# Output normalisation of seven sequences on ScalarE, and small VectorE steps as reductions along the free axis

### Which function is being tuned?

```python
def _layernorm(x, axis=-1, eps=1e-05):
    m = jnp.mean(x, axis=axis, keepdims=True)
    v = jnp.var(x, axis=axis, keepdims=True)
    return (x - m) / jnp.sqrt(v + eps)

# x: (64, 256, 256), ctx_1024: (64, 77, 256)
x = _layernorm(x + _L0_attn_ref(x, L0_attn_Wq, L0_attn_bq, L0_attn_Wk, L0_attn_bk, L0_attn_Wv, L0_attn_bv, L0_attn_Wp, L0_attn_bp), axis=-1)
x = _layernorm(x + _L0_xattn_ref(x, ctx_1024), axis=-1)
x = _layernorm(x + _L0_ffn_ref(x, L0_ffn_weight), axis=-1)
```

### Which lines change?

`least`, `vareps` and `negmean` become reductions along the free axis of one input; for this `rowmax` gets a fourth column, which takes the minimum and is read by GpSimd in place of `negmax`, and `mv` gets a third column that holds eps. The output of sequences 0 to 6 is normalised on ScalarE, with a shift computed on GpSimd; the two halves of sequence 7 stay on VectorE (`norm2_last`). The orders of all five engines are written anew; of these only the ends of three are shown, besides the beginning of the loads. The order of the first loads is changed, and of the idle matmuls that TensorE does (`warm...`), seven (`warmV`) are gone, four are added early (`warmA`) and four late (`warmC`).

```diff
 "tensor":
-        "... h1T*2 xav score*2 warmC "
-        "h2T warmC pT*2 xav*2 ffn warmC h2T*3 warmC*6 ffn*3 ",
+        "... h1T xav h1T "
+        "score*2 h2T warmC pT*2 xav*2 ffn h2T*3 warmC*4 ffn*2 warmC*4 ffn ",
 "scalar":
-        "... norm0 exp h1T_copy exp wfsum norm0 softmax h1T_copy p2T ynT_hi*2 softmax p2T h1T_copy*2 norm1 "
-        "norm0 softmax*2 p2T h2T_hi p2T norm0 norm1 h2T_hi*3 norm1*2 ",
+        "... norm0 exp norm2 exp wfsum h1T_copy exp norm0 softmax h1T_copy p2T ynT_hi norm2 ynT_hi softmax norm2 "
+        "p2T h1T_copy norm1 h1T_copy norm0 softmax*2 p2T h2T_hi p2T norm0 norm1 h2T_hi*3 norm1*2 norm2*2 ",
 "vector":
-        "... z2 stats2*2 aggr2*2 "
-        "norm2*2 z0 stats0 aggr0 y sc ctxc norm2 y ynT rsum ynT sc z1 ... "
-        "stats2*2 aggr2*2 norm2*4 ",
+        "... z2 aggr0 stats2*2 aggr2*2 z0 stats0 aggr0 y ctxc sc y "
+        "rsum ynT*2 sc z1 ... "
+        "z2 aggr1*2 h2T_lo*2 stats2 h2s aggr2 z2 h2T_lo stats2 h2s aggr2 z2*2 stats2*2 aggr2*2 norm2_last*2 ",
 "sync":
-        "load_w load_xT load_bp load_xT load_vecs load_w*4 copy_masks load_xT*2 stk*2 ... "
+        "load_xT load_w*2 load_vecs load_w load_xT copy_masks load_bp load_w*2 load_xT*2 stk*3 ... "
...
-        rowmax = sb("rowmax", [P, 2, 2, 4, 3])
-        negmax = sb("negmax", [P, T, 4, 2])
+        rowmax = sb("rowmax", [P, 2, 2, 4, 4])
...
-        mv = sb("mv", [P, NB, 3, T, 2])
+        mv = sb("mv", [P, NB, 3, T, 3])
...
             def store(n, k):
-                sp.wait_ge(norm_ok[2], upto(n, k))
+                if n < WHOLE:
+                    sp.wait_ge(norm_ok[2], upto(n, k))
+                else:
+                    sp.wait_ge(last_ok, k + 1)
...
-                pool.tensor_copy(hi, negmax[:, :, :, :]).then_inc(neghi_ok, 1)
+                by_block = rowmax[:, g % 2].rearrange("p a j b -> p b j a")[:, 0:4:3]
+                pool.tensor_copy(hi, by_block).then_inc(neghi_ok, 1)
                 pool.wait_ge(neghi_ok, g + 1)
-                pool.tensor_tensor(out=lo, in0=negmax[:, :, :, :], in1=hi, op=ALU.subtract).then_inc(negmax_ok, 1)
+                pool.tensor_tensor(out=lo, in0=by_block, in1=hi, op=ALU.subtract).then_inc(negmax_ok, 1)
...
-                    if ln < 2:
+                    if ln < 2 or n < WHOLE:
                         pool.wait_ge(rstd_ok[ln], upto(n, k))
+                        pool.wait_ge(mean_ok[ln], upto(n, k))
                         pool.tensor_tensor(out=shift[:, b, ln, ts], in0=negmean[:, b, ln, ts], in1=rstd[:, b, ln, ts],
                                            op=ALU.mult).then_inc(shift_ok[ln], inc)
...
+            def normalize_output(n, k):
+                b = n % NB
+                act.wait_ge(shift_ok[2], upto(n, k))
+                for t in range(T):
+                    z = o_sb[:, b, t, :]
+                    last = act.activation(z, z, ACT.Identity, bias=shift[:, b, 2, t:t + 1], scale=rstd[:, b, 2, t:t + 1])
+                last.then_inc(norm_ok[2], 2)
...
+            dve.memset(mv[:, :, :, :, 2:3], EPS).then_inc(vcst, 1)
...
                 if r == 0 and g - 1 > 0:
-                    dve.wait_ge(neg_ok, g - 1)
-                dve.tensor_reduce(rowmax[:, g % 2, r // 2, 2 * (r % 2):2 * (r % 2) + 2, :],
+                    dve.wait_ge(negmax_ok, g - 1)
+                dve.tensor_reduce(rowmax[:, g % 2, r // 2, 2 * (r % 2):2 * (r % 2) + 2, 1:4],
...
-                if g > 0:
-                    dve.wait_ge(negmax_ok, g)
-                by_block = rowmax[:, g % 2].rearrange("p a j b -> p b j a")
-                dve.tensor_tensor(out=negmax[:, :, :, :], in0=by_block[:, 0:3:2], in1=by_block[:, 1:3],
-                                  op=ALU.min).then_inc(neg_ok, 1)
+                by_unit = rowmax[:, g % 2].rearrange("p a j b -> p (a j) b")
+                dve.tensor_reduce(by_unit[:, :, 0], by_unit[:, :, 1:3], axis=AX.X, op=ALU.min).then_inc(neg_ok, 1)
...
-                    last = dve.tensor_scalar(vareps[:, b, ln, ts], mv[:, b, ln, ts, 1], EPS, None, ALU.add)
-                    if ln < 2:
-                        last = dve.tensor_scalar(negmean[:, b, ln, ts], mv[:, b, ln, ts, 0], -1.0, None, ALU.mult)
-                    last.then_inc(var_ok[ln], inc)
+                    dve.tensor_reduce(vareps[:, b, ln, ts], mv[:, b, ln, ts, 1:3], axis=AX.X, op=ALU.add)\
+                        .then_inc(var_ok[ln], inc)
+                    if ln < 2 or n < WHOLE:
+                        dve.tensor_reduce(negmean[:, b, ln, ts], mv[:, b, ln, ts, 0:1], axis=AX.X, op=ALU.max,
+                                          negate=True).then_inc(mean_ok[ln], inc)
...
-            def normalize_output(n, k):
-                b = n % NB
-                dve.wait_ge(rstd_ok[2], upto(n, k))
-                for t in halves(n, k):
-                    z = o_sb[:, b, t, :]
-                    last = dve.tensor_scalar(z, z, mv[:, b, 2, t, 0:1], rstd[:, b, 2, t:t + 1], ALU.subtract, ALU.mult)
-                last.then_inc(norm_ok[2], len(halves(n, k)))
+            def normalize_last(i, k):
+                b = WHOLE % NB
+                dve.wait_ge(rstd_ok[2], upto(WHOLE, k))
+                z = o_sb[:, b, k, :]
+                dve.tensor_scalar(z, z, mv[:, b, 2, k, 0:1], rstd[:, b, 2, k:k + 1], ALU.subtract, ALU.mult)\
+                    .then_inc(last_ok, 1)
```

More of the change, by code:

```diff
@@ L44 @@
 PARTS = {"qk": 2, "kq": 2, "qB": 2, "maxr": 8, "least": 2, "negmax": 2, "mT": 2, "nmT": 2, "exp": 8, "sel": 8, "av": 4, "y": 2,
-         "div": 2, "ynT": 2, "ynT_hi": 2, "ynT_lo": 2, "first_proj": 2, "h2s": 2, "hi": 2, "lo": 2, "stk": 2}
+         "div": 2, "ynT": 2, "ynT_hi": 2, "ynT_lo": 2, "first_proj": 2, "h2s": 2, "hi": 2, "lo": 2, "stk": 2, "norm2_last": 2}
 BY_HALF = ("proj z0 stats0 aggr0 pow0 norm0 h1T h1T_copy score sc softmax rsum pT p2T xav z1 stats1 aggr1 pow1 norm1 "
@@ L51 @@
     "tensor":
[7 rows of a table removed]
-    "scalar":
[L60 to L67, removed]
-        "norm0 softmax*2 p2T h2T_hi p2T norm0 norm1 h2T_hi*3 norm1*2 ",
@@ L69 @@
-    "vector":
-        "xT_lo w_lo*3 maxr*2 abs_part maxr*2 least maxr tern_scale w_lo maxr*2 tern_sign maxr least bias_copy maxr*3 y "
-        "maxr least maxr ynT tern_sign maxr*2 y maxr least tern_join maxr ynT maxr*3 least z0 stats0 maxr aggr0 y "
[4 rows of a table removed]
-        "aggr0 sc maxr y maxr least rsum ynT aggr2 maxr norm2 z1 maxr sc maxr stats1 rsum aggr1 maxr ynT least y maxr "
[4 rows of a table removed]
-    "gpsimd":
-        "xT_lo qB negmax lo qB sel*2 lo negmax sel xT_lo sel*3 lo sel negmax div ynT_lo sel*3 div lo negmax xT_lo bias "
[5 rows of a table removed]
[7 rows of a table added]
@@ new lines @@
+    "scalar":
+        "xT_hi w_hi*3 kq*2 xT_hi v_copy xT_hi kq w_hi kq hi*2 v_copy nmT xT_hi exp*4 nmT exp kq exp hi exp*2 nmT exp kq "
+        "exp*2 hi v_copy exp nmT ynT_hi*2 xT_hi exp*2 kq hi exp nmT exp*2 norm0 exp kq hi exp ynT_hi*2 h1T_copy v_copy "
+        "xT_hi nmT exp softmax exp kq p2T exp hi norm0 exp h1T_copy exp nmT softmax exp*2 kq exp norm1 p2T v_copy hi "
+        "nmT h2T_hi ynT_hi exp kq exp*2 ynT_hi hi xT_hi norm1 exp nmT exp h2T_hi kq exp hi norm0 exp v_copy ynT_hi exp "
+        "h1T_copy ynT_hi exp nmT softmax exp*2 xT_hi p2T kq exp hi nmT exp*2 kq exp norm1 exp hi h2T_hi v_copy exp nmT "
+        "norm0 exp ynT_hi*2 kq exp h1T_copy hi exp*2 nmT norm2 exp softmax kq exp hi norm2 exp norm0 p2T v_copy ynT_hi "
+        "exp nmT h1T_copy ynT_hi exp softmax exp p2T exp norm1 exp nmT h2T_hi exp*2 norm1 exp h2T_hi nmT ynT_hi exp "
+        "ynT_hi exp norm0 exp norm2 exp wfsum h1T_copy exp norm0 softmax h1T_copy p2T ynT_hi norm2 ynT_hi softmax norm2 "
+        "p2T h1T_copy norm1 h1T_copy norm0 softmax*2 p2T h2T_hi p2T norm0 norm1 h2T_hi*3 norm1*2 norm2*2 ",
@@ new lines @@
+    "vector":
+        "xT_lo w_lo*3 maxr abs_part maxr*3 least maxr tern_scale maxr tern_sign maxr*2 least maxr*4 least y maxr "
+        "bias_copy maxr*2 y tern_sign maxr ynT least ynT tern_join maxr*2 w_lo maxr*2 least y z0 maxr stats0 aggr0 maxr "
+        "ynT maxr y maxr ynT least maxr sc maxr z0 stats0 aggr0 maxr*2 least y rsum maxr sc z1 maxr stats1 aggr1 maxr "
[7 rows of a table added]
+    "gpsimd":
+        "xT_lo qB*2 lo negmax*2 lo xT_lo sel*4 xT_lo sel*2 lo negmax sel div sel*3 div negmax lo sel xT_lo sel*2 "
+        "ynT_lo*2 bias negmax lo div sel*3 pow0 bias div ynT_lo*2 negmax lo xT_lo sel*5 pow0 lo negmax sel*3 pow1 sel "
+        "bias negmax div*2 lo sel*4 pow1 ynT_lo*2 negmax lo sel*2 div sel pow0 div lo negmax xT_lo sel ynT_lo sel bias "
[3 rows of a table added]
@@ L88 @@
     "sync":
-        "load_w load_xT load_bp load_xT load_vecs load_w*4 copy_masks load_xT*2 stk*2 load_ctx stk load_x*2 load_xT "
-        "load_ctx stk load_ctx load_xT*2 stk load_x*2 stk load_x stk*2 load_xT stk*4 load_ctx load_x*2 load_ctx*2 stk "
-        "load_x stk load_ctx*2 store*9 ",
```

(43 more changed lines are left out.)

### Where does the old version spend its time?

The page is one execution under the profiler, slowest core; times in us unless marked ns, Lnnn a source line. Parts: engine busy times, 40 slices in busy tenths (PEclk is TensorE's granted clock), DMA queues, the critical chain, the costliest instruction groups (busy, mean ns, idle before and its releaser), DMA issues.

```text
span 212.0 us, 6847 instructions; the slowest of 8 cores (207.6 to 212.0 us)
## 1 busy us (share of the span) xinstructions
PE 191.0 (90%) x2636; PEld 146.5 (69%) x2636; DVE 159.2 (75%) x390; ACT 127.5 (60%) x255; POOL 131.2 (62%) x229
## 2 busy tenths in 40 slices
PE   7799998998989997999999999999999799989940
PEld 2488656776776975888778787878866577666530
DVE  4525654559387676689879688887898999989994
ACT  2733533658648765486686938666967456756610
POOL 7410464558947968398377695867746956954432
PEclk9999999999999999799999999999999999999995
DMA  5910246168645563435063433357653010210004
GB/s 135 257 64 3 44 107 148 33 141 217 147 109 123 152 131 94 104 63 131 16 140 73 92 76 77 74 116 212 176 115 107 8 53 3 99 49 5 2 0 148
DMA packets 20962, 20.37 MB, mean 96 GB/s; under 512 B 2681, under 2 KB 19266, under 8 KB 20930
## 3 DMA queue, kind: packets, MB, share of 16 engines
q1 hardware_dynamic: 20930, 19.94, 38.7%
HBM read 6.77 MB, written 2.10 MB: 42 GB/s over the span
## 4 chain that ended last, share of the span: by engine, by line
PE 44%; DVE 23%; SPq 8%; issue 8%; DMA 7%; POOL 5%; ACT 2%; DVEq 0%; POOLq 0%; ACTq 0%
PE ps_head L817 13%; PE ps_max L959 12%; DVE rowmax L665 6%; PE ps_av L1026 6%; DMA k_cross<-qk_parts 5%; SPq L346 4%; DVE bnst L734 3%; SPq L348 3%; DMA w_raw<-in_weights 2%; PE ps_max L965 2%; PE ps_tail L817 2%; DVE o_sb L759 2%; PE ps_tail L1121 2%; POOL qk_parts L414 2%; DVE h L701 2%
## 5 line engine op out<-in xcount | busy, mean ns | idle before, releaser
L665 DVE TENSOR_REDUCE rowmax<-ps_max 128x6 f32<-128x768 f32 x64 | 60.7, 948 | 35.0 <-PE ps_max L965 34.6
L536 ACT ACTIVATE probs<-ps_st 128x768 f32<-128x768 f32 x64 | 51.9, 811 | 39.7 <-PE ps_st L981 39.1
L400 POOL TENSOR_SCALAR_AFFINE_SELECT probs<-probs 128x512 f32<-128x512 f32 x64 | 39.8, 642 | 16.5 <-ACT probs L536 16.4
L959 PE MATMUL ps_max<-k_stack,q_stack 32*128 32x256 f32 x224 | 31.5, 298 | 4.3 <-DMA k_cross<-qk_parts 2.5
L969 PE MATMUL ps_st<-q_stack,k_stack 32*128 32x256 f32 x224 | 31.5, 299 | 0.0
L959 PEld LDWEIGHTS ps_max<-k_stack,q_stack 32*128 32x128 f32 x224 | 21.2, 182 | 14.3 <-DVE rowmax L665 3.9
L462 POOL TENSOR_TENSOR rstd<-vareps,neg_half 128x2 f32<-128x2 f32 (+1 forms) x27 | 18.2, 677 | 19.3 <-DVE negmean L749 14.7
L1026 PE MATMUL ps_av<-probs,v_ext 128*32 128x128 f32 (+1 forms) x512 | 26.3, 331 | 0.5 <-POOL probs L400 0.4
L959 PE MATMUL ps_max<-k_cross,q_stack 32*128 32x256 f32 x224 | 25.6, 274 | 0.0
L969 PE MATMUL ps_st<-q_stack,k_cross 32*128 32x256 f32 x224 | 25.4, 274 | 0.0
L817 PE MATMUL ps_head<-xT_hi,wqk_hi 128*128 128x256 f32 x64 | 20.1, 315 | 2.3 <-DVE wqk_lo L621 1.3
(11 more groups left out here) (163 smaller groups left out, 513.6 us busy)
## 6 DMA issues: line engine op xcount, KB each, us to landing
q_stack<-qk_parts SPq DMA_DIRECT2D x28, 128.0 KB, 2.4
k_stack<-qk_parts SPq DMA_DIRECT2D x28, 128.0 KB, 2.4
k_cross<-qk_parts SPq DMA_DIRECT2D x56, 64.0 KB, 2.1
xT_raw<-in_xT SPq DMA_DIRECT2D x8, 256.0 KB, 4.0
xt<-in_x SPq DMA_DIRECT2D x8, 256.0 KB, 3.2
out<-o_sb SPq DMA_DIRECT2D x7, 256.0 KB, 2.2
w_raw<-in_weights SPq DMA_DIRECT2D x5, 256.0 KB, 5.3
ctx_sb<-in_ctx SPq DMA_DIRECT2D x8, 77.0 KB
```

Source lines behind the costliest of these rows:

```text
L400: pool.affine_select(out=part, in_=part, compare_op=ALU.is_ge, fill=0.0, base=0, pattern=[[0, 4], [1, P]], channel_multiplier=-1).then_inc ...
L536: act.activation(probs[:, g % 2, r].rearrange("p b h q -> p h b q"), ps_st[:, :].rearrange("p (h b q) -> p h b q", h=2, b=4)[:, :, 0:3], A ...
L665: dve.tensor_reduce(rowmax[:, g % 2, r // 2, 2 * (r % 2):2 * (r % 2) + 2, :], ps_max[:, :].rearrange("p (h w) -> p h w", h=2)[:, :, 0:3 * ...
L959: return pe.matmul(ps_max[:, 512 * h + at:512 * h + at + keys.stop - keys.start], q[:, queries], key[:, keys], start=start, stop=False, sk ...
```

### How long did it take before?

| what | value |
|---|---|
| time, median of 3 runs | 215.5 us (213.56 to 215.68) |
| time of the profiled execution | 213.76 us |
| span of its slowest core | 212.0 us |
| spans of the 8 cores | 207.6 to 212.0 us |
| TensorE busy | 191.0 us (90%) |
| VectorE busy | 159.2 us (75%) |
| ScalarE busy | 127.5 us (60%) |
| GpSimd busy | 131.2 us (62%) |

### Did it help?

Change in run time: -3.5%.

The change makes the kernel faster, by more than was forecast. The median is 208.76 us (4 runs, 206.15 to 210.62) against 215.59 us before (4 runs, 213.56 to 216.11). The ratio is 0.965, with an interval of 0.956 to 0.974, and the range of the prediction, 209.3 to 215.4 us, does not hold the time. The profiled execution took 206.15 us.

A forecast was written before the change was run, and what follows sets the result against it. TensorE was taken to bound most of the kernel, with a chain from engine to engine from 170 us on. Terms 0.5 + 1.0 + 1.05 + 0.8 + 0.5 = 3.85 us, taken as 3: 215.5 - 3 = 212.5 us, range 209.3 to 215.4.

The forecast's parts named there:

- VectorE would shed about 12.5 us: Whole kernel: 8.0 us of normalisations, 2.8 us on vareps and 2.9 us on the minimum go, 1.2 us of negmean comes.
- in the stretches bound by TensorE nearly all of this is hidden: Where TensorE is busy 24.36 of 25 us (120 to 145 us), the relief of VectorE was counted as only 0.5 us.
- three places: On the path to the end, normalisations leaving VectorE were to save about 1 us, 1.05 us and about 0.8 us.
- 0.5 us for the vareps steps: In the tail, eps steps made cheaper as reductions were to save 0.5 us.
- The first place: Normalisation pair at 184.68 us, taking 2.00 us, said to hold the last attention read back until 186.60: about 1 us.
- The second place: Normalisation pair at 179.75 us, said to be a piece of the chain of waits: 1.05 us.
- The third place: Six normalisations in a row for 2.02 us from 207.13 us; with two left, about 0.8 us was to come off.
- The named rival: ScalarE normalisations ahead of exponentials starve TensorE, 0.6 us at each of seven sequences: about 217 us; slower by over 1%: 0.09.

### Why was the prediction wrong, point by point?

**The main cause.** The kernel is faster because the steps of all engines were ordered anew and VectorE no longer normalises the output of seven sequences; neither half did it alone where it was tried. Spans are compared as sums of three stretches (up to the first row maximum; from there to the last read of attention, on cores with an undisturbed TensorE clock; behind it): 208.3 us before, 203.4 us after. With the old orders put back into the changed kernel the sum is 209.5 us, so the orders are worth 6.1 us there. About 1.1 us of that is where the normalisations stand among ScalarE's exponentials, and other places in the old orders were not tried. The new orders alone, with the old arithmetic and the normalisation on VectorE, bring the sum to 207.7 us, and the normalisation on ScalarE alone to 209.2 us. The two together, with the three small steps in their old forms, give 204.4 us, and a time of 209.06 us against 208.76 us for the whole change. The new orders with the reductions, but with the normalisation on VectorE, were not run. The idle matmuls, which the new orders place anew, are not what shortened the middle: between the first row maximum and the last read of attention they take up 2.8 us of TensorE's time before and 2.7 us after. Towards the end there are 13 in place of 10, three more and not the four that the description of the change gives; no run tried them by themselves.

**That VectorE would shed about 12.5 us was right.** It is busy 147.3 us in place of 159.2 us, 11.9 us less. The eps step fell from 275 to 157 ns, the minimum from 353 to 163 ns, and a normalisation costs ScalarE 591 ns, against the 0.6 us and 0.17 us forecast.

**The step that failed is "in the stretches bound by TensorE nearly all of this is hidden; I count 0.5 us there".** Between the first row maximum and the last projection matmuls, the part that TensorE bounds, the kernel is 2.5 us shorter, and the start gave 1.1 us more. A busy share of 24.36 of 25 us was read as if the stretch had nothing to give. It had. In the kernel before, TensorE's waits between the first row maximum and the last read of attention came to 5.6 us in 170 us: 1.5 us for the addition that empties the bank `ps_tail`, 1.2 us for row maxima, 0.8 us for the transfer `k_cross<-qk_parts`, and several of 0.3 to 0.8 us for the small parts of the row maximum and the masked exponentials. Adding up starts from matmul to matmul between the same two points, on cores with an undisturbed clock, the change took 1.5 us from what stands ahead of the projection's first matmuls (5.0 to 3.6 us), 1.0 us ahead of those of queries and keys (8.0 to 7.0 us), 1.0 us ahead of attention (24.0 to 22.9 us) and 0.7 us ahead of the transposed row maxima (4.4 to 3.7 us); 1.6 us came back ahead of the row-maximum pass (21.3 to 22.9 us). Of the 3.7 us between these two points, 1.0 us is only that the read comes sooner behind TensorE's last attention matmul (0.07 in place of 1.03 us), when TensorE has done five transposes fewer. The 1.0 us at queries and keys is there with the new orders alone, and absent with the reductions or the normalisation alone. It is spread over 56 matmuls, in gaps too short for the list of waits (150 ns and more), and a stretch in which TensorE is called busy for 97% can hold them.

**"On the path to the end I count three places", 2.85 us of the sum, was the second failure.** With the 0.5 us for the vareps steps, 3.35 us was forecast for the last part. From the end of the last projection matmuls to the end of the span, which holds all of these places, it measured 1.3 us (32.6 to 31.3 us).

The first place was a pair of normalisations that would hold the last read of attention back by about 1 us. It did: the read began 1.03 us after TensorE's last attention matmul had ended, and 0.07 us after it once the pair was gone. But nothing that ends the kernel hung on that read. The last output addition starts 19.95 us behind the end of that matmul before, 20.11 us after the change, and 19.82 us with only the normalisation moved. So the wait was read rightly, and its worth was about nothing. With only the normalisation moved to ScalarE, the sum of the stretches even rose from 208.3 to 209.2 us.

The second place, the pair ahead of the addition `h<-ps_tail,xt`, is of the same kind: that addition began 1.3 us after its projection matmuls, and 0.1 us after them once the pair was gone. With only the normalisation moved, TensorE's last attention matmul still ended 6.5 us behind those of the projection, where it was 6.2 us before; in the whole change it is 5.9 us.

The third place, the normalisations in a row at the very end, did shrink, and by more than the 0.8 us forecast. In the kernel after, on core 0, ScalarE has the last whole sequence done while VectorE normalises only two halves:

```profile
198.92 1.09 ACT L570 ACTIVATE o_sb<-o_sb,shift,rstd 128x256 f32<-128x256 f32 x2 [1.47 <-POOL shift L469]
...
199.68 1.07 POOL L464 TENSOR_TENSOR rstd<-vareps,neg_half 128x1 f32<-128x1 f32 x2 [0.80 <-DVE vareps L757]
...
200.26 0.93 DVE L769 TENSOR_SCALAR o_sb<-o_sb,mv,rstd 128x256 f32<-128x256 f32 x2 [0.39 <-POOL rstd L464]
```

From the start of the last output addition to the end of the last normalisation it is 3.0 us in place of 3.6 us, and the last store ends 2.2 us behind that in place of 2.9 us. That is 1.3 us together. Why the store takes less was not tried; with only the normalisation moved it ended 2.7 us behind.

**"With 0.5 us for the cheaper vareps steps in the tail" named the right mechanism and only a part of its place.** With the reductions alone, from the end of the last projection matmuls to the end of the span it is 31.9 us in place of 32.6 us, all of it ahead of the last attention matmul; once the normalisation is on ScalarE the reductions give 0.1 us there. They gave more in the kernel at large: 1.6 us between the first row maximum and the last read in the old orders and 1.8 us in the new, once TensorE's waits for the k_cross transfer are left out. Those waits grew as the rest shrank, and of the 1.8 us only 0.5 us was kept.

**The order of the first loads was not priced at all.** It stood in the diff. Loading the input ahead of the weights, and the second piece of the weights ahead of the vectors, with ScalarE's first steps put in the same order, brings the first row maximum from 13.3 to 12.3 us with nothing else changed. By itself this did not shorten the sum (209.0 against 208.3 us).

**The named rival, exponentials held up by normalisations on ScalarE,** did not come about in the change: there the exponentials behind a normalisation start 0.04 us after their scores. It did with the old orders. With only the normalisation moved, two exponentials start 0.9 and 1.3 us after their scores (core 2), TensorE's start-to-start time ahead of its scores in the middle grows from 2.4 to 3.0 us, and this ate most of the 0.9 us that was gained behind the last attention matmul.

### What carries over to other kernels?

A hand-written order and the load of an engine have to be priced together: here each gave 0.6 us or less by itself and 4.9 us with the other and three cheaper steps. So a diff that does both is priced by the waits of the limiting engine, listed one by one through the whole kernel, and by its start-to-start times, and not by the busy share of a stretch. That an instruction is held back is not yet a loss: look for what hangs on it and whether that ends the kernel, before counting the time. When two kernels are compared between two instructions, check that these stand at the same place in the work of the limiting engine; here 1.0 us moved from one stretch to the other because the read that served as the cut came sooner. Two-number operations of VectorE that sit beside long GpSimd operations are worth writing as one-input reductions, as the next section shows.

### What did the runs show of the hardware?

A VectorE operation of 0.17 us by itself took up to 1.30 us while GpSimd ran a long operation: the eps step (`vareps`, mean and variance of a token to the variance plus eps) as a tensor_scalar took 153 to 1298 ns on core 0 of the kernel before, and as a reduction 154 to 159 ns in the kernel after. With the new orders alone, core 4, a pair of normalisations took 0.88 us at one place and 1.94 us at another, beside GpSimd's operations. The Trainium skill, "SBUF — State Buffer", section "Who interferes with whom", states that VectorE and GpSimd share a pair of ports that one of them holds for a whole instruction, that `tensor_scalar` can need it and that `tensor_reduce` never contends for it on trn2. The trace agrees: on core 0 of the kernel before, the eps step of 1.30 us ends at 164.45 us and GpSimd's pair of operations at 164.42 us, and as a reduction the same step took 0.16 us beside them.

The Trainium skill's "VectorE: DVE Perf Modes", section "Rules for kernel authors", calls `tensor_reduce` the slowest operation of VectorE and advises to consider restructuring where it is on a hot path. At 2 to 16 elements per partition no run here shows that: the reductions took 157 and 163 ns on average, against 275 and 353 ns for the forms they replaced, and an eps step that GpSimd did not hold took 153 ns in the old form.

Relief of one wait of TensorE came back in part as another. TensorE's waits for the transfer of `k_cross` between the first row maximum and the last read of attention were 0.3 us (median) in the change without the reductions and 1.7 us in the whole change. The transfers took no longer to land (a median of 2.1 us in the kernel before and in the one after); that they were needed sooner is the likely reason and was not shown.
